# Two subtractions per block moved from VectorE to GpSimd in the split stage of a graph kernel

### What does this kernel compute?

```python
def _L0_gnn_ref(x, edge_index, ...):
    xt = (x @ W.T + bias).reshape(n, H, C)
    alpha_src = jnp.sum(xt * a_src, axis=-1)
    alpha_dst = jnp.sum(xt * a_dst, axis=-1)
    row, col = (edge_index[0], edge_index[1])
    alpha = jax.nn.leaky_relu(alpha_src[row] + alpha_dst[col], NEG_SLOPE)
    amax = jax.ops.segment_max(alpha, col, num_segments=n)
    ex = jnp.exp(alpha - amax[col])
    ...

def reference(x, src, dst, edge_type_64, ...):
    edge_index = jnp.stack([src, dst])
    x = _layernorm(x + _L0_gnn_ref(x, edge_index, ...), axis=-1)
    x = _layernorm(x + _L1_gnn_ref(x, edge_index, ...), axis=-1)
    x = _layernorm(x + _L2_gnn_ref(x, edge_index, ...), axis=-1)
    x = _layernorm(x + _L3_gnn_ref(x, ..., edge_index, edge_type_64, 0), axis=-1)
    return x
```

### What was edited?

GpSimd makes both subtractions, ahead of its store issues of the same block. VectorE keeps the passes and runs those of block t in step t. The store of the turned counts of block t-1 is issued after the subtractions of block t; the last one follows the loop. Every wait on `cnt_ready` alone becomes one on `first_ready` and `cnt_ready`, the subtractions also wait for the mask of block t-2, and there is no wait between the two subtractions.

```diff
 @block.sync
             def load(t, b, kk):
                 if used(kk):
+                    sp.wait_ge(first_ready, t - B + 1)
                     sp.wait_ge(cnt_ready, t - B + 1)
                     sp.wait_ge(edge_ready, t - B + 1)
 @block.gpsimd
-            def store(t, b, kk):
-                pool.wait_ge(cnt_ready, t + 1)
-                pool.sem_inc(k.issue, 1)
-                pool.dma_start(d.cnt[bass.ds(t, 1), :, :].rearrange("s p f -> p (s f)"), cnt[b][:, 0:NC]).then_inc(cnt_out[b], 16)
+            pool.wait_ge(padding_set, B + 1)
+
+            def store_turned(t, b):
                 pool.wait_ge(turned_copied, (t + 1) * G)
                 pool.sem_inc(k.issue, 1)
                 pool.dma_start(cntT_cols[:, :, bass.ds(t, 1), :].rearrange("p j w n -> p (j w) n"),
                                cntT[b][:, :].rearrange("p (j n) -> p j n", n=P)).then_inc(cntT_out[b], 16)
-            ring(pool, W, B, store)
+
+            def step(t, b, kk):
+                pool.wait_ge(cum_in[b], (kk + 1) * 16)
+                if used(kk) or b:
+                    pool.wait_ge(edge_ready, t)
+                if used(kk):
+                    pool.wait_ge(cnt_out[b], kk * 16)
+                    pool.wait_ge(turned, (t - B + 1) * G)
+                    pool.wait_ge(masks_made, t - B + 1)
+                nc.gpsimd.tensor_tensor(cnt[b][:, 0:QC], cum[b][:, 0:QC], edge[(b - 1) % B][:, :], ALU.subtract).then_inc(first_ready, 1)
+                nc.gpsimd.tensor_tensor(cnt[b][:, QC:NC], cum[b][:, QC:NC], cum[b][:, 0:NC - QC], ALU.subtract).then_inc(cnt_ready, 1)
+                if used(kk) or b:
+                    store_turned(t - 1, (b - 1) % B)
+                pool.wait_ge(first_ready, t + 1)
+                pool.wait_ge(cnt_ready, t + 1)
+                pool.sem_inc(k.issue, 1)
+                pool.dma_start(d.cnt[bass.ds(t, 1), :, :].rearrange("s p f -> p (s f)"), cnt[b][:, 0:NC]).then_inc(cnt_out[b], 16)
+            ring(pool, W, B, step)
+            store_turned(W - 1, (W - 1) % B)
 @block.vector
             def step(t, b, kk):
-                dve.wait_ge(cum_in[b], (kk + 1) * 16)
-                if used(kk) or b:
-                    dve.wait_ge(edge_ready, t)
-                if used(kk):
-                    dve.wait_ge(cnt_out[b], kk * 16)
-                    dve.wait_ge(turned, (t - B + 1) * G)
-                nc.vector.tensor_tensor(cnt[b][:, 0:QC], cum[b][:, 0:QC], edge[(b - 1) % B][:, :], ALU.subtract).then_inc(first_ready, 1)
-                dve.wait_ge(first_ready, t + 1)
-                nc.vector.tensor_tensor(cnt[b][:, QC:NC], cum[b][:, QC:NC], cum[b][:, 0:NC - QC], ALU.subtract).then_inc(cnt_ready, 1)
-                if used(kk) or b:
-                    lower(t - 1, (b - 1) % B)
+                lower(t, b)
             ring(dve, W, B, step)
             ...
-            lower(W - 1, (W - 1) % B)
 @block.tensor
             def step(t, b, kk):
+                pe.wait_ge(first_ready, t + 1)
                 pe.wait_ge(cnt_ready, t + 1)
 @block.scalar
+                act.wait_ge(first_ready, t + 1)
                 act.wait_ge(cnt_ready, t + 1)
```

### What did one profiled run look like?

One profiled execution on the slowest core, in us unless ns is written; L12 is line 12 of the kernel. 1 busy time (PEld: TensorE's weight loads), 2 busy tenths in 40 slices (PEclk: granted clock), 3 DMA queues, 4 the chain that ended last, 5 costly groups with the idle time before them and its releaser, 6 DMA issues. The chain is left out here.

```text
span 7096.4 us, 136727 instructions
## 1 busy us (share of the span) xinstructions
PE 5054.5 (71%) x29725; PEld 3373.4 (48%) x29725; DVE 4557.9 (64%) x11212; ACT 3201.7 (45%) x9222; POOL 3284.5 (46%) x3737
## 2 busy tenths in 40 slices
PE   8500002777333787888997999996999996999995
PEld 4200001322223233334445777775777775777774
DVE  9600002999899998932006777775777775777776
ACT  0000001555432886820005666664666664666664
POOL 1777774111110000000006777774777775777773
PEclk9655556999656998999998999998999998999998
DMA  0010000111686211255765777776777776777775
GB/s 18 16 26 2 2 2 23 74 73 69 237 280 217 75 64 52 73 203 212 275 235 153 191 186 185 184 182 142 191 186 184 185 185 142 193 185 185 184 185 122
DMA packets 942752, 989.65 MB, mean 139 GB/s; under 512 B 134280, under 2 KB 817797, under 8 KB 926496
## 3 DMA queue, kind: packets, MB, share of 16 engines
q1 hardware_dynamic: 809780, 699.34, 33.9%
q0 software_dynamic: 127664, 286.49, 15.9%
q10 hardware_dynamic: 5184, 2.38, 0.1%
HBM read 680.67 MB, written 414.38 MB: 154 GB/s over the span
## 5 line engine op out<-in xcount | busy, mean ns | idle before, releaser
L1796 POOL DMA_INDIRECT hop_tail_rows<-nodes,hop_tail_at x2496 | 2366.0, 948 | 2402.0 <-DVE hop_tail_at L1944 1653.8
L1902 ACT ACTIVATE hop_ex<-hop_ps_logit,hop_neg_max 128x128 f32<-128x128 f32 x2496 | 882.5, 366 | 792.2 <-DVE hop_neg_max L1972 746.9
L2002 DVE SCALAR_TENSOR_TENSOR hop_state<-hop_state,hop_scale,hop_ps_sum 128x128 f32<-128x128 f32 x2496 | 860.8, 345 | 67.4 <-PE hop_ps_sum L1845 1.1
L1845 PEld LDWEIGHTS hop_ps_sum<-hop_rt,hop_exT 128*128 128x128 f32 x4992 | 654.1, 192 | 313.6 <-issue 156.5
L930 POOL DMA_INDIRECT slots<-edges_rec,edges_pos_i x689 | 665.9, 966 | 212.5 <-issue 209.5
L1859 PE MATMUL hop_ps_logit<-hop_right,hop_left 128*128 128x128 f32 x4992 | 722.8, 288 | 0.0
L1838 PE MATMUL hop_ps_right<-hop_rtT,graph_kw 128*128 128x512 f32 x1248 | 694.3, 638 | 0.9 <-ACT hop_rtT L1889 0.6
L1983 DVE TENSOR_TENSOR hop_rt<-hop_tail_rows,hop_ps_rel 128x512 f32<-128x512 f32 x624 | 428.8, 687 | 401.3 <-DMA hop_tail_rows<-nodes,hop_tail_at 371.3
L1246 PE MATMUL asum_ps<-asum_e_all,asum_lhs 128*99 128x416 f32 (+3 forms) x1600 | 574.5, 502 | 153.9 <-DVE asum_e_all L1209 153.9
L1859 PEld LDWEIGHTS hop_ps_logit<-hop_right,hop_left 128*128 128x128 f32 x4992 | 603.9, 191 | 141.4 <-issue 141.4
L1845 PE MATMUL hop_ps_sum<-hop_rt,hop_exT 128*128 128x128 f32 x4992 | 662.4, 276 | 6.2 <-ACT hop_exT L1894 6.1
(11 more groups left out here) (448 smaller groups left out, 9244.7 us busy)
## 6 DMA issues: line engine op xcount, KB each, us to landing
state<-hop_state SPq DMA_DIRECT2D x624, 258.0 KB
hop_left<-left SPq DMA_DIRECT2D x2496, 64.0 KB
cum<-count_cum POOLq DMA_DIRECT2D x368, 391.0 KB
layers_cnt<-cnt SPq DMA_DIRECT2D x75, 1562.5 KB, 6.7
hop_kinds<-type_rows SPq DMA_DIRECT2D x207, 384.0 KB
cntT<-split_cntT POOLq DMA_DIRECT2D x25, 1600.0 KB, 9.1
hop_tail_rows<-nodes,hop_tail_at POOLq DMA_INDIRECT x2496
split_cum<-cum SPq DMA_DIRECT2D x25, 1564.0 KB
```

The source lines that it names most:

```text
L1796: pool.indirect_dma_start(tail_rows[b][:, j, :], None, table_rows, bass.IndirectOffsetOnAxis(ap=tail_at[b][:, j:j + 1], axis=0)).then_inc( ...
L1845: mm = nc.tensor.matmul(ps_sum[s.slot(SUMS)][:, u * D:(u + 1) * D], exT[s.slot(2)][:, j * P:(j + 1) * P], rt[s.slot(6)][:, j, :], start=(j ...
L1902: act_ex = nc.scalar.activation(ex[s.slot(2)][:, at], ps_logit[s.slot(2)][:, at], ACT.Exp, bias=neg_max[s.slot(2)][:, u:u + 1], accum_out= ...
L2002: nc.vector.scalar_tensor_tensor(state[b][:, u, 0:D], was, scale[n][:, u:u + 1], ps_sum[s.slot(SUMS)][:, u * D:(u + 1) * D], ALU.mult, ALU ...
```

### What were the times without the change?

| | before |
|---|---|
| time, median of 3 runs | 7096.26 us |
| time of the profiled execution | 7099.22 us |
| its span in the profile | 7096.4 us |
| VectorE busy, 2000 to 2100 us | 99.80 us of 100 |
| ScalarE busy, 2000 to 2100 us | 40.78 us |
| TensorE busy, 2000 to 2100 us | 33.55 us |
| GpSimd busy, 2000 to 2100 us | 11.38 us |
| share of DMA engines, 2000 to 2100 us | 0.82, at 280 GB/s |

### Did it help?

Run time went up by 1.2%.

The changed kernel takes 7186.0 us (median of 4 runs, 7183.57 to 7189.66) against 7096.0 us before (4 runs). The ratio is 1.0125, with a 95% interval of 1.0112 to 1.0137: 90 us slower.

What follows compares the result with a forecast made beforehand. VectorE was taken to bound the split stage, taking turns with GpSimd: 13.63 + 6.7 + 0.2 is 20.5 us a block, 3.4 more; over 24 blocks +83 us gives 7179 us. Predicted 7180 us, range 7130 to 7235.

Steps and rivals of the forecast that it cites:

- VectorE bounds the split stage: Split stage, 25 blocks of about 17 us: VectorE's subtractions (0.96 + 2.60 us) and four minimum passes (13.63 us) fill each block.
- The two engines take turns: Split stage: VectorE's passes and GpSimd's subtractions, each reading two SBUF tensors, were not expected to run side by side.
- The price per block: Split stage: 13.63 us of passes, 6.7 of GpSimd subtractions and 0.2 for handovers make 20.5 us a block, 3.4 more.
- The whole loss in the split stage: Whole kernel: only the split stage's +83 us over 24 blocks was added, giving 7179 us; no other stage changes.
- The later store of the turned counts is off the path: Split stage, GpSimd's store issues: the turned store, issued later, was claimed to lie off the path that sets the time.
- The way to a faster kernel: Rival in the split stage: passes keep 13.63 us beside subtractions, blocks take about 13.8 us, total about 7020 us; faster: 0.14.

### Why was the prediction right, and where it was not?

The forecast was 7180 us, 84 us slower, because VectorE and GpSimd would take turns in the split stage; measured were 90 us. The mechanism was right, but the whole 84 us were to come from the split stage. Of the 91.6 us between the two profiled spans, 57.9 stand there and 31.6 in the last stage, to which the forecast gave no change. The forecast had some 25 us too much in the one and 31.6 too little in the other; that these nearly cancelled was luck.

**VectorE bounds the split stage: right.** In the kernel before it was busy 422 of 429 us there, and after the change 468 of 487 us, most of the rest being the wait for the first block.

**The two engines take turns: right, and the main cause.** A minimum pass that reads two tensors from SBUF and a GpSimd subtraction that reads two do not run together; each waits for the other's current instruction to end. The 96 passes took 333.1 us before and 459.0 us after (mean times count), 126 us more, with single passes stretched from 3.47 to 5.04 us by the small subtraction and to between 7.3 and 7.6 us by the large one. With memsets in place of the subtractions, so that GpSimd worked longer but read nothing, the passes were all back at 3.47 us and the kernel took 7039.0 us. With only the small subtraction on GpSimd one pass per block was stretched, and the kernel took 7140.0 us. The Trainium skill, SBUF — State Buffer, Who interferes with whom, says that VectorE's second SBUF input comes through the read interface it shares with GpSimd, and that such an instruction contends with a GpSimd instruction that reads, not with one that only writes: both runs agree.

**The price per block: mis-sized.** The prediction added 13.63 us of passes, 6.7 us of subtractions and 0.2 us for handovers to 20.5 us a block, +83 us in the stage. Measured were 19.0 us a block (456.4 us from the first pass of block 1 to the end of the last, over 24 blocks), and the stage grew by 57.9 us. The estimate of 6.7 us, scaled from a memset, was too high: alone the subtractions take 1.84 + 4.34 = 6.18 us. And VectorE loses less than that, 5.5 us (126 / 23) in each of the 23 blocks whose passes have subtractions beside them. There was no handover cost but the reverse. A small subtraction that came in during a pass ended 1.69 us after the pass, against 1.84 us alone, a large one 4.19 against 4.34 us, and the waiting passes ended 3.28 us after the subtraction, against 3.47 us. So 0.15 us of each subtraction and 0.19 us of each pass held nobody up, and 6.18 less 2 x 0.15 and 2 x 0.19 is 5.5 us. By its 4.50 us for 2,048 elements the Trainium skill, GPSIMD Engine Reference, Elementwise — side-by-side cycle accounting, would give an estimate of 6.9 us for the two subtractions; the trace has 6.18 us, and decides.

The stage's sum, by the traces: +126.0 us in the 96 passes; +5.65 us in the four passes of block 0, which took 13.73 instead of 8.08 us; +3.3 us of idle time between blocks; +2.1 us at the start, where GpSimd's first subtractions take 2.6 us longer than VectorE's; and 79.2 us less for the 23 pairs of subtractions, 3.44 us each, that stood between VectorE's passes (the first two blocks' stood ahead of them). That is +57.9 us, as measured.

**The whole loss in the split stage: the step that failed.** The prediction added the stage's +83 us to the old time and got 7179 us, so it put every other stage at no change. The last stage, which starts 1,500 us after the split stage ends, cost another 31.6 us. There GpSimd issues 2,496 gathers one behind the other, and after a subtraction has once run on it each takes at least 951 instead of 940 ns. From the first gather to the last that made 27.5 us. One subtraction of a 128 x 1 tile added to the old kernel, with nobody waiting for it, made it 28 us slower (7124.2 us), with the same 11 ns per gather; memsets in place of the subtractions did not lengthen the gathers, nor did reordering the stores. Gathers that were issued before the first subtraction kept their 954 ns (minimum) in both kernels. The other 4.1 us stand behind the last gather, where the six kernels' profiles vary between 89.8 and 94.8 us without regard to subtractions. Why a subtraction leaves the issues slower was not found out.

**The later store of the turned counts is off the path: right.** With that store alone moved one block later the kernel took 7097.4 against 7095.8 us, no measurable difference.

**The way to a faster kernel** needed the passes to keep their length beside GpSimd, for some 79 us saved and a time near 7020 us. They do keep it when GpSimd only writes. With the real subtractions they don't, so that saving was never there.

### What carries over to other kernels?

Before moving work from a full VectorE to an idle GpSimd, look at what VectorE runs meanwhile. Here both read two tensors from SBUF and took turns, so the move freed 3.4 us of VectorE per block and cost it 5.5 us. Compare the length of unchanged instructions before and after: a waiting instruction shows as a longer one, and the busy share hides it. Then cut the whole span into stretches, since a loss can stand in a stage that was never touched.

### What did the runs show of the hardware that was not expected?

- A subtraction on GpSimd leaves its later gathers 11 ns slower each: 938 to 940 ns at least and 944 ns in the median in the three kernels without one, 951 and 955 ns in the three with one. A single subtraction of 128 x 1 elements, 1,900 us earlier, was enough.
- In turn-taking, the wait is counted in the length of the waiting instruction, on either engine. Two short pieces escape it: 0.15 us of each subtraction and 0.19 us of each pass.
- Which work of GpSimd holds a VectorE instruction up depends on that instruction's form. The passes with two tensors read kept 3.47 us beside memsets. The four with one tensor read, which took 1.84 us each (median) in the kernel before, took 23.03 us together instead of 8.08. Nor was that turn-taking: the two longest, of 7.75 and 9.89 us, ended only 1.64 and 1.65 us after the last of three and four memsets in a row. The Trainium skill, SBUF — State Buffer, Who interferes with whom, says that `tensor_scalar` can enter 2-port modes, and that VectorE in such a mode contends with GpSimd, without a condition that GpSimd reads. These four are of that operation, and their waits beside memsets agree.
- GpSimd's subtraction took 1.84 us for 782 elements and 4.34 us for 2,346, which is 1.60 ns per element and some 0.6 us whatever the length (2.50 us over 1,564 elements).
